# Projections with weight blocks that wait for one engine each, rows scaled and rotated in PSUM and the root taken from the sums; attention with 416 rounded keys

### Which function is being tuned?

```python
x = x + _L0_ffn_ref(_L0_cond_ref(x, ...), ...)
# _L1_cond_ref; here x is (32, 32, 512)
D, HQ, HK = (128, 32, 8)
PAGES, PSIZE, NPP = (64, 32, 16)
def _rmsnorm(t, w):
    var = jnp.mean(t * t, axis=-1, keepdims=True)
    return t * jax.lax.rsqrt(var + EPS) * w
q = _rope(_rmsnorm(x @ Wq.T, q_norm_w), pos)      # 4096 columns
k = _rope(_rmsnorm(x @ Wk.T, k_norm_w), pos)      # 1024 columns
v = x @ Wv.T                                      # 1024 columns
k_all = concatenate([k_cache[block_table], k])    # 512 cached keys + 32 new = 544
scores = einsum('bqhd,bkhd->bhqk', q, repeat(k_all, 4)) / sqrt(D)
o = softmax(where(valid, scores, -1e30)) @ v_all
return o.reshape(bsz, seqlen, HQ * D) @ Wo.T
```

### What was edited?

- The root: ScalarE's `Sqrt` takes the sums of squares with scale 1/D and epsilon as bias (a new constant in `stat`), behind its own squares. VectorE computes mean plus epsilon, which the Newton step still needs, after the root.
- Scaling: ScalarE scales the rows in place in their PSUM bank, and VectorE's rotation reads PSUM. The SBUF buffer `X_XN` is gone; TensorE may write a bank again once the rotation (`ab_ok`) has read it, before once the scaling (`sc_ok`) had.
- Weight blocks: in chunks behind one that moved Wo, block 0 waits for ScalarE alone and block 1 for VectorE alone.
- Attention: 13 pages (416 keys) go through the rounded matmuls, and 128 keys through the one in full float32; the rounding and splitting of keys grow with it.

```diff
--- before.py
+++ after.py
@@ -92,7 +92,7 @@
 M_W = (16 * KB, 64 * KB)
 M_FB, M_LG = 2, 104 * KB
 M_XH, M_TB, M_ST, M_XL = 32 * KB, 48 * KB, 80 * KB, 88 * KB
-X_XN, X_RA, X_RB, X_JK = 0, 4 * KB, 8 * KB, 12 * KB
+X_RA, X_RB, X_JK = 4 * KB, 8 * KB, 12 * KB
 NCH = (HQ + 2 * HK) * D // 512
 NROT = (HQ + HK) * D // 512 * NT
 NST = NCH * NT
@@ -261,6 +261,7 @@
         M_OT, M_QT = 56 * KB, 104 * KB
         M_QH, M_QL = 44 * KB, 92 * KB
         M_KS, RING = 27 * KB, 4
+        ROUND = 13
         GU = 4
 
         A_OG, M_HD, M_LA, M_LB = 0, 16 * KB, 40 * KB, 88 * KB
@@ -779,6 +780,7 @@
                     pe.wait_ge(slot_in[par], landed)
                 if act is not None:
                     pe.wait_ge(wj_act, act)
+                if dve is not None:
                     pe.wait_ge(wj_dve, dve)
                 for k in range(4):
                     last = tp(bank(4 + j % 2, P, k * P), raw(par, k, j))
@@ -825,7 +827,7 @@
                     if known and s - 4 >= NROT:
                         pe.wait_ge(v_cp, s - 3 - NROT)
                     elif not known or s >= 4:
-                        pe.wait_ge(sc_ok, s - 3)
+                        pe.wait_ge(ab_ok, s - 3)
                     for j in range(NJ):
                         xh, xl = (rounded(a + j * TOK + t * P, P) for a in (M_XH, M_XL))
                         wh, wl = (rounded(M_W[par] + a + j * 512) for a in (0, 8 * KB))
@@ -836,8 +838,14 @@
                     if not known or 0 <= s - 3 < NROT:
                         turn(s - 3, (t + 1) % 2, known and s < 5)
                     if t < 4 and not (known and c == NCH - 1):
-                        b = base + max(0, t - 1)
-                        weight_job(next_slot(c)[1], t, next_slot(c)[2], b, b)
+                        after_wo = not known or 1 <= c <= 8
+                        if t == 0 and after_wo:
+                            weight_job(next_slot(c)[1], t, next_slot(c)[2], act=base)
+                        elif t == 1 and after_wo:
+                            weight_job(next_slot(c)[1], t, next_slot(c)[2], dve=base)
+                        else:
+                            b = base + max(0, t - 1)
+                            weight_job(next_slot(c)[1], t, next_slot(c)[2], b, b)
                     if t >= 4 and (not known or c < 8):
                         b = (3, 4, 5, 5)[t - 4]
                         weight_job(0, t - 4, c * 16 + 288, base + b, base + (4 if t == 6 else b))
@@ -850,7 +858,7 @@
             for c in range(8, NCH):
                 project_chunk(c, c % 2)
 
-            pe.wait_ge(sc_ok, NROT)
+            pe.wait_ge(ab_ok, NROT)
             pe.wait_ge(v_cp, NST - NROT)
 
             pe.wait_ge(rt_cp, NROT)
@@ -863,13 +871,13 @@
                 par, h = (u // HK) % 2, u % HK
                 qh, ql = (rounded(a + par * HQ * S + h * P, P) for a in (M_QH, M_QL))
 
-                kh, kl = (rounded(M_KS + (u % RING) * 2 * KEYS + a, 9 * S) for a in (0, KEYS))
-                o = bank(2 * (u % 2), 9 * S, 512 - 9 * S)
+                kh, kl = (rounded(M_KS + (u % RING) * 2 * KEYS + a, ROUND * S) for a in (0, KEYS))
+                o = bank(2 * (u % 2), ROUND * S, 512 - ROUND * S)
                 mm(o, qh, kh, True, False)
                 mm(o, qh, kl, False, False)
                 mm(o, ql, kh, False, True)
-                mm(bank(2 * (u % 2) + 1, 8 * S), v(M_, M_QT + par * HQ * S + h * P, [1, P]),
-                   v(A_, A_KT + par * KTB + 9 * 256 + h * S, [256, 8], [1, S]), True, True).then_inc(s_done, 1)
+                mm(bank(2 * (u % 2) + 1, KEYS - ROUND * S), v(M_, M_QT + par * HQ * S + h * P, [1, P]),
+                   v(A_, A_KT + par * KTB + ROUND * 256 + h * S, [256, KEYS // S - ROUND], [1, S]), True, True).then_inc(s_done, 1)
 
             def turn(i, u):
 
@@ -1153,12 +1161,10 @@
             def project_chunk(c, par):
                 known = isinstance(c, int)
 
-                def normalise(s, g, b, early):
+                def normalise(s, g, b):
                     act.wait_ge(nf_ok, s + 1)
-                    if not early:
-                        act.wait_ge(ab_ok, s - 1)
                     for a in range(4):
-                        last = nc.scalar.activation(v(x1T, X_XN + g * 512 + a * P, [1, P]), bank(b, P, a * P), ACT.Copy,
+                        last = nc.scalar.activation(bank(b, P, a * P), bank(b, P, a * P), ACT.Copy,
                                                     scale=stat[:, 16 + g * 4 + a:17 + g * 4 + a])
                     last.then_inc(sc_ok, 1)
 
@@ -1186,10 +1192,11 @@
                             last = nc.scalar.activation(v(x1T, X_JK + a * P, [1, P]), bank(t % 4, P, a * P), ACT.Square,
                                                         accum_out=stat[:, g * 4 + a:g * 4 + a + 1])
                         last.then_inc(sq_ok, 1)
-                        act.wait_ge(ms_ok, s + 1)
-                        nc.scalar.activation(stat[:, 32 + g * 4:36 + g * 4], stat[:, g * 4:g * 4 + 4], ACT.Sqrt).then_inc(sd_ok, 1)
+                        act.wait_ge(sq_ok, s + 1)
+                        nc.scalar.activation(stat[:, 32 + g * 4:36 + g * 4], stat[:, g * 4:g * 4 + 4], ACT.Sqrt, bias=stat[:, 48:49],
+                                             scale=1.0 / D).then_inc(sd_ok, 1)
                     if not known or 0 <= s - 1 < NROT:
-                        normalise(s - 1, 1 - g, (t - 1) % 4, known and s < 3)
+                        normalise(s - 1, 1 - g, (t - 1) % 4)
                     if not known or 0 <= s - 3 < NROT:
                         turned(s - 3, c if t >= 3 else c - 1, (t - 3) % NT)
                     if known and s >= NROT:
@@ -1228,8 +1235,8 @@
                     act.wait_ge(q_in[par], ii * QIN + 32)
                 if h % 2 == 0:
                     copy(rounded(M_QH + par * HQ * S + h * P, 2 * P), v(M_, M_QT + par * HQ * S + h * P, [1, 2 * P])).then_inc(qh_ok, 1)
-                copy(rounded_blocks(M_KS + (u % RING) * 2 * KEYS, 9),
-                     v(A_, A_KT + par * KTB + h * S, [256, 9], [1, S])).then_inc(kh_ok, 1)
+                copy(rounded_blocks(M_KS + (u % RING) * 2 * KEYS, ROUND),
+                     v(A_, A_KT + par * KTB + h * S, [256, ROUND], [1, S])).then_inc(kh_ok, 1)
 
             def expo(i, u):
                 g = u % 2
@@ -1576,6 +1583,7 @@
                     tt(wide(A_ if half else M_, (A_Z1 if half else M_U) + a * 512), bank(2 + n % 2),
                        wide(A_, A_RH + half * 512), ALU.mult).then_inc(z_ok, 1)
 
+            ve.memset(stat[:, 48:49], EPS)
             dve.wait_ge(seq_in, 16)
             dve.wait_ge(tab_in, 16)
             dve.wait_ge(pad_out, 16)
@@ -1639,30 +1647,29 @@
                 def factors(s, g, early):
                     ms, sd = stat[:, g * 4:g * 4 + 4], stat[:, 32 + g * 4:36 + g * 4]
                     y, z = stat[:, 16 + 4 * g:20 + 4 * g], stat[:, 24 + 4 * g:28 + 4 * g]
-                    dve.wait_ge(sq_ok, s + 1)
+                    dve.wait_ge(sd_ok, s + 1)
                     ts(ms, ms, 1.0 / D, ALU.mult, EPS, ALU.add).then_inc(ms_ok, 1)
                     if not early:
                         dve.wait_ge(sc_ok, s - 1)
-                    dve.wait_ge(sd_ok, s + 1)
-
                     ve.reciprocal(y, sd).then_inc(nw_ok, 1)
                     dve.wait_ge(nw_ok, s * 3 + 1)
                     tt(z, y, y, ALU.mult).then_inc(nw_ok, 1)
                     dve.wait_ge(nw_ok, s * 3 + 2)
+                    dve.wait_ge(ms_ok, s + 1)
                     stt(z, z, -0.5, ms, ALU.mult, ALU.mult).then_inc(nw_ok, 1)
                     dve.wait_ge(nw_ok, s * 3 + 3)
                     stt(y, z, 1.5, y, ALU.add, ALU.mult).then_inc(nf_ok, 1)
 
-                def rotate(s, g, t, early, keys):
+                def rotate(s, g, t, b, early, keys):
                     dve.wait_ge(sc_ok, s + 1)
                     if not early:
                         dve.wait_ge(rt_done, s - 1)
                         dve.wait_ge(rot_ok, s - 1)
                     tb = M_TB + t * 512 + (256 if keys else 0)
-                    tt(v(x1T, X_RA + g * 512, [P, 4], [1, P]), v(x1T, X_XN + g * 512, [P, 4], [1, P]),
+                    tt(v(x1T, X_RA + g * 512, [P, 4], [1, P]), v(PS, b * 512, [P, 4], [1, P]),
                        v(M_, tb, [0, 4], [1, P]), ALU.mult)
                     for a in range(2):
-                        last = tt(v(x1T, X_RB + g * 512 + 64 * a, [P, 4], [1, 64]), v(x1T, X_XN + g * 512 + 64 - 64 * a, [P, 4], [1, 64]),
+                        last = tt(v(x1T, X_RB + g * 512 + 64 * a, [P, 4], [1, 64]), v(PS, b * 512 + 64 - 64 * a, [P, 4], [1, 64]),
                                   v(M_, tb + P + 64 * a, [0, 4], [1, 64]), ALU.mult)
                     last.then_inc(ab_ok, 1)
 
@@ -1671,7 +1678,7 @@
                     if not known or s < NROT:
                         factors(s, g, known and s < 2)
                     if not known or 0 <= s - 1 < NROT:
```

(8 more changed lines are left out.)

### Where does the old version spend its time?

One profiled execution on the slowest core, in us unless ns is written; L12 is line 12 of the kernel. 1 busy time (PEld: TensorE's weight loads), 2 busy tenths in 40 slices (PEclk: granted clock), 3 DMA queues, 4 the chain that ended last, 5 costly groups with the idle time before them and its releaser, 6 DMA issues.

```text
span 1486.1 us, 31141 instructions
## 1 busy us (share of the span) xinstructions
PE 1408.6 (95%) x8757; PEld 1197.1 (81%) x8757; DVE 951.9 (64%) x2759; ACT 901.2 (61%) x2746; POOL 576.7 (39%) x680
## 2 busy tenths in 40 slices
PE   4989998988999999799999999999999999999999
PEld 3855556777777777599999999999999999888876
DVE  6435326777777784188888888788888886333334
ACT  3011125777777775288888888888888886333321
POOL 2100001233323235767777777677677760000000
PEclk8997999999999999899999999999999999999999
DMA  6701654454444345878888888888888885534401
GB/s 178 285 11 57 199 180 145 145 168 156 152 145 141 116 153 165 271 253 284 282 282 279 281 280 287 281 289 293 289 287 286 280 278 163 162 120 123 138 1 57
DMA packets 231144, 295.08 MB, mean 199 GB/s; under 512 B 29018, under 2 KB 167834, under 8 KB 231090
## 3 DMA queue, kind: packets, MB, share of 16 engines
q1 hardware_dynamic: 199890, 189.67, 39.0%
q0 software_dynamic: 31200, 104.73, 21.2%
HBM read 232.39 MB, written 61.95 MB: 198 GB/s over the span
## 4 chain that ended last, share of the span: by engine, by line
PE 72%; ACT 12%; DVE 9%; issue 3%; DMA 2%; SPq 2%; ACTq 0%; DVEq 0%
PE PS L612 62%; PE PS L609 11%; ACT x1T L1161 4%; ACT x1T L1186 4%; DVE stat L1400 3%; ACT M_ L1078 2%; DVE x1T L1397 1%; ACT R_ L1078 1%; ACT A_ L1078 1%; DVE A_ L1394 1%; DMA scratch_vn<-M_ 1%; DVE A_ L1397 1%; DVE R_ L1397 1%; DVE A_ L1679 1%; SPq L302 1%
## 5 line engine op out<-in xcount | busy, mean ns | idle before, releaser
L612 PE MATMUL PS<-R_ 128*128 128x512 f32 (+4 forms) x2952 | 712.3, 385 | 18.4 <-DVE R_ L1397 10.6
L612 PEld LDWEIGHTS PS<-R_ 128*128 128x128 f32 (+3 forms) x2952 | 526.1, 193 | 116.5 <-issue 12.0
L1078 ACT ACTIVATE M_<-PS 128x512 f32<-128x512 f32 (+2 forms) x490 | 270.8, 554 | 177.9 <-PE PS L609 99.6
L609 PE MATMUL PS<-cst,M_ 128*128 128x128 f32 x1632 | 253.2, 278 | 29.7 <-DVE A_ L1679 21.4
L609 PEld LDWEIGHTS PS<-cst,M_ 128*128 128x128 f32 x1632 | 200.7, 143 | 69.3 <-issue 34.3
L542 POOL TENSOR_TENSOR x1T<-x1T 128x512 f32<-128x512 f32 x80 | 102.9, 1286 | 383.1 <-DVE x1T L1397 383.1
L564 POOL DMA_INDIRECT A_<-scratch_kT,idc x212 | 207.2, 978 | 61.7 <-issue 53.8
L612 PE MATMUL PS<-M_ 128*128 128x128 f32 (+1 forms) x1408 | 226.8, 305 | 0.4 <-ACT M_ L1078 0.4
L1397 DVE TENSOR_TENSOR R_<-A_,R_ 128x288 fp32r<-128x288 f32 (+2 forms) x312 | 169.2, 544 | 75.5 <-ACT R_ L1078 74.9
L1719 DVE CUSTOM_DVE_ANT_0 M_<-PS,M_ 128x544 f32<-128x544 f32 x256 | 184.3, 720 | 37.3 <-issue 28.3
L612 PEld LDWEIGHTS PS<-M_ 128*128 128x128 f32 x1408 | 179.7, 192 | 28.9 <-issue 27.6
(11 more groups left out here) (106 smaller groups left out, 1124.0 us busy)
## 6 DMA issues: line engine op xcount, KB each, us to landing
A_<-scratch_kT SPq DMA_DIRECT2D x300, 128.0 KB
scratch_qT<-M_ SPq DMA_DIRECT2D x32, 512.0 KB, 3.0
M_<-scratch_qT SPq DMA_DIRECT2D x32, 512.0 KB
scratch_oT<-M_ SPq DMA_DIRECT2D x30, 512.0 KB, 6.1
A_<-scratch_oT SPq DMA_DIRECT2D x8, 1920.0 KB, 10.5
A_<-scratch_kpad POOLq DMA_DIRECT2D x4, 2048.0 KB, 13.1
M_<-in_L_cond_k_cache SPq DMA_DIRECT2D x8, 1024.0 KB, 7.1
scratch_kT<-A_ SPq DMA_DIRECT2D x8, 1024.0 KB, 5.2
```

What stands on the lines that cost most here:

```text
L609: return nc.tensor.transpose(o, i, cst[0:rows, C_ID:C_ID + rows])
L612: return nc.tensor.matmul(o, l, r, start=start, stop=stop)
L1078: return nc.scalar.activation(o, i, ACT.Copy)
```

### How long did it take before?

| what | value |
|---|---|
| time, median of 3 runs | 1489.28 us (1488.28 to 1490.19) |
| profiled execution | 1487.92 us, span 1486.1 us |
| granted clock of TensorE, mean | 0.974 |
| PE busy | 1408.6 us (95%) |
| PEld busy | 1197.1 us (81%) |
| DVE busy | 951.9 us (64%) |
| ACT busy | 901.2 us (61%) |
| POOL busy | 576.7 us (39%) |
| chain that ended last | PE 72%, ACT 12%, DVE 9%, issue 3%, DMA 2% |

### Faster or slower?

Faster: a run takes 3.8% less time than it did.

The changed kernel takes 1432.62 us (median of 4 runs, 1427.37 to 1436.44) against 1488.78 us before (median of 4): the ratio is 0.9621, with a 95% interval of 0.9587 to 0.9655. It is 56 us faster. The forecast had 71 us; the time lies inside its range.

What follows compares the result with a forecast made beforehand. The prediction took ScalarE's wait before the root to pace the rotated projections, with TensorE next, and TensorE to bound attention. 1489 - 43 - 31 = 1415 us; it said 1418 us, range 1396 to 1446.

Steps and rivals of the forecast that it cites:

- 43 us for the projections: Rotated projections: root straight from the sums brings a chunk from 34 to 29.7 us; 10 chunks save about 43 us.
- 31 us for attention: Attention, TensorE full: the unit of 2.42 us loses 0.10 to 0.15 us; 0.12 us times 256 units taken.
- The new pace: Rotated projections: ScalarE's loop falls to about 3.25 us, so TensorE holds the step at about 3.5 us.
- VectorE's part in it: Rotated projections: VectorE keeps its work, with PSUM as source, and runs close to TensorE's 3.5 us a step.
- no other gap: Rotated projections: ScalarE idles 0.80 us of each 4.05 us step before the root and nowhere else, so sets the pace.
- fill small gaps: Start of a chunk in the projections: weight blocks waiting for one engine fill small gaps; no separate size given.
- the price of a longer rounded matmul: Attention: three rounded matmuls grow from 288 to 416 columns, from 0.16 to 0.18 us each, 0.54 us together.
- The product in full precision: Attention's tail: 256 columns at about 0.43 us become one product of 128 columns, 0.27 us at most.
- A rotation out of PSUM that slows VectorE: Projections: VectorE sets 4.4 us a step, adding 28 us; with key loads holding attention, 1517 us; slower 0.02.
- Key loads that hold attention at its old pace: Attention: key loads cancel its gain; together with VectorE's slower rotation in the projections, 1517 us; slower 0.02.

### Why was the prediction right, and where one of its terms was wrong?

**The cause of the result.** The kernel became 56 us faster, and 34 to 43 us of that are there because ScalarE's root no longer waits for VectorE. In the 80 steps of the rotated projections ScalarE had stood idle between the squares and the root for 69.4 us in all, 0.81 us in 37 of them and up to 1.31 us in others; now it does not wait there. A step took 4.05 us and now takes 3.61 us. With this part alone in the kernel before, it took 1445.26 us, 43 us less; with this part alone taken out of the changed kernel, it took 1466.55 us, 34 us more. The other parts alone gave 11.5 us (weight blocks that wait for one engine), 12.6 us (416 rounded keys) and 3 us (scaling in place, rotation out of PSUM). The four sum up to 70 us, and together they give 56 us.

**How near the sum came, and by what luck.** The prediction had 43 us for the projections and 31 us for attention, 74 us in sum, and said 71 us; 56 us were measured. In the profiles the rotated stretch gave 52.7 us, 10 us more than forecast, and attention 10.5 us, 20 us less; about 6 us were lost in stretches for which the prediction had no term. The misses lie in opposite directions, so the total is nearer than its parts, and that is luck.

**The new pace was named rightly, VectorE's part in it was not.** The prediction said that TensorE would take over at about 3.5 us a step, from 2.6 us of weight loads and matmuls and 0.9 us of transposes. The chain of waits of the changed kernel has 2.74 + 0.87 = 3.61 us, and nothing but TensorE. A chunk was put at 29.7 us and takes 29.0 us. VectorE was said to run close to that pace; it is busy for 41.5 of 58 us in two chunks of the changed kernel. And ScalarE's program was said to have no other gap than the one before the root: before, it also waited for TensorE's matmuls once in each of eight chunks, 17.1 us in all.

**Why an operation on 128x4 numbers held ScalarE for 0.8 us.** The prediction named the wait but not why it was so long. In the timeline of before:

```profile
552.35 1.29 POOL L542 TENSOR_TENSOR x1T<-x1T 128x512 f32<-128x512 f32 x1 [2.77 <-DVE x1T L1397]
...
552.92 0.74 DVE L1400 TENSOR_SCALAR stat<-stat 128x4 f32<-128x4 f32 x1
```

VectorE's small operation starts while GpSimd adds the rotated rows and ends within 0.02 us of the end of that addition (553.66 and 553.64). Where GpSimd does not run, the same instruction takes a quarter of that, also before:

```profile
478.51 0.17 DVE L1400 TENSOR_SCALAR stat<-stat 128x4 f32<-128x4 f32 x1 [2.02 <-ACT x1T L1186]
```

The Trainium skill, "SBUF — State Buffer", section "SBUF: two separate sides", says that VectorE, in an operation in a 2-port mode or with two inputs in SBUF, and GpSimd share a pair of ports as an exclusive lock, held for a whole instruction. By that rule, the trace agrees: of the 80 runs of this operation in the kernel before, the 70 that began during an addition lasted 0.58 to 1.24 us and all ended 0.02 to 0.03 us after it; the 10 others took 0.17 us. No run took GpSimd's addition away, so the lock is read from the trace and not isolated. The change did not remove the collision from the program: in some of the changed kernel's steps the operation still takes 0.4 to 0.98 us beside the addition. It took the operation out of ScalarE's way.

**Why the parts do not add up.** Before, TensorE waited at the end of each of eight chunks for VectorE's last copy of Wo, 2.66 us, and behind that idle stretch twelve weight loads took 4.18 us in place of 2.58 us, at a granted clock of 0.66 over 5 us and of 0.95 over the chunk. Once ScalarE is faster this wait shrinks to 0.64 us without any change to the weight blocks, and the granted clock of the stretch is 1.00. The rotated stretch lost 44.6 us by the root alone, 11.8 us by the weight blocks alone and 5.9 us by the work in PSUM alone, 62.3 us in sum, but 52.7 us by all three: about 10 us were counted twice. The prediction said that the weight blocks' new waits "fill small gaps"; by themselves they were worth 11.5 us.

**The term that was mis-sized: attention.** The prediction gave it 31 us; it measured 10.5 us in the changed kernel, and the 416 keys alone made the kernel 12.6 us faster. The step that failed is the price of a longer rounded matmul. Three of 288 columns start 0.48 us before the next product; the prediction divided this by three, took 0.16 us each, and drew a line from there to 0.215 us at 512 columns, which was read from weight loads in a row of twelve and put 416 columns at 0.18 us. So the three were to grow by 0.06 us; they grew by 0.17 us, to 0.65 us from start to start. The 0.48 us hold a part that does not grow with the columns, about 0.1 us that lies between the first matmul and the second, and the dividing spread it over the width. The starts of single matmuls of one row would have given the right slope from the trace of before: 0.13 us at 288 columns and 0.227 us at 512, so 0.185 us at 416, and 0.186 us was measured. The product in full precision erred the other way: it was put at up to 0.27 us for 128 columns and took 0.21 us. Together 0.91 us were to become 0.76 to 0.81 us, and became 0.86 us. What grows between 288 and 416 is the columns alone: one cycle of 2.4 GHz for a rounded column (0.17 us for 3 x 128) and four for one in full precision (0.43 us for 256, 0.21 us for 128), so 3 x 128 cycles more and 4 x 128 less, 0.053 us a unit. The spacing of the units shows just that, 2.17 us before and 2.115 us after for the shortest kind of unit; 256 x 0.053 us is 13.6 us. The same reckoning for 160 rounded keys failed by 18 us (649.3 us of attention in place of 631), so the reckoning is shown between 288 and 416 columns and not below.

**What was given back.** In the changed kernel 15 of the 256 units of attention, at two places in each sixteen, take 2.85 to 2.93 us in place of 2.56 us, about 5 us in all. Just ahead of each of these 15 VectorE splits the longer keys while GpSimd writes the mask row, and the subtraction takes 0.94 to 1.01 us in place of 0.59 us. With the 416 keys alone it was three units and three such subtractions, and in the kernel before none. So the long units and the long subtractions go together here; no run moved the mask row away. The subtraction ends 0.95 us before GpSimd's operation does, so what slows it is not the wait to the very end seen above. The stretch between the last rotated row and the first unit, which ends on stores and loads, grew from 49.2 to 54.3 us. It was 55.9 us with the root alone, 54.0 us with the work in PSUM alone and 46.4 us with the weight blocks alone; no run isolates why.

**The rivals.** A rotation out of PSUM that slows VectorE was the prediction's way to a slower kernel: the three products take 1.35 us out of PSUM and 1.36 us out of SBUF, and that part alone made the kernel 3 us faster. Key loads that hold attention at its old pace did not appear either: the DMA share is 0.86 after and 0.85 before.

### What carries over to other kernels?

Where a small operation of one engine stands between two of another, look at how long it takes beside the engine that shares its ports, and see whether the receiver can compute it itself: here a bias and a scale inside the root were worth 34 to 43 us of 1488. Price a change of width by the difference between two widths of the same instruction, both read in the same way from one start to the next, and not by a spacing to another kind of instruction divided by the count. Test parts one at a time before adding up their gains: a wait at the end of a chunk may shrink by itself once a slower engine elsewhere is faster.

### What did the runs show of the hardware?

- A `TENSOR_SCALAR` on 128x4 float32 numbers took 0.17 us alone and 0.58 to 1.24 us when it started during GpSimd's 1.29 us addition; in 70 of 70 such cases it ended 0.02 to 0.03 us after the addition.
- A VectorE subtraction of 128x416 numbers took 0.59 us, and 0.94 to 1.01 us in 15 cases in which it started during GpSimd's `TENSOR_SCALAR` on 128x544; there it ended 0.95 us before GpSimd did, by spans that are rough on GpSimd.
- Rounded (fp32r) matmuls with 128x128 weights, three in a row up to the start of the next product: 0.38 us for 160 columns, 0.48 us for 288, 0.65 us for 416. From the units' spacing (2.31 us with 160 rounded columns, 2.17 us with 288, where the columns alone make 0.053 us), a rounded matmul of 160 columns costs about 0.03 us over its 0.067 us of columns, so about 0.1 us; the second and third of the three start 0.11 us apart. The Trainium skill, "TensorE: Matmul & The Clock Gate", section "LDWEIGHTS (loading the stationary operand)", puts a weight load at its columns divided by 1.2 in ns, as an estimate 0.107 us for 128; a load that no longer hides behind 160 columns would be near the measured 0.1 us. The trace's own records of these loads last longer, 0.19 us each, and overlap the matmuls. That it is the load was not isolated.
- Idle time of 2.66 us on TensorE at each chunk's end went with a granted clock of 0.66 over the 5 us behind it (0.95 over the chunk), so partly at the lower of its two levels, 1.2 and 2.4 GHz, and with twelve weight loads in 4.18 us; with 0.64 us of it the granted clock stayed at 1.00 and they took 2.58 us.
- ScalarE scaling 128x128 in place in PSUM was no slower than into SBUF: 1.09 to 1.10 us against 1.13 us for four.
